# Graph network on one core: 49 lots of edges instead of 50, 14 of them beside the adjacency and 35 in the propagation

**Trace summary.** How to read it: one execution, slowest core, us unless ns; L and a number is a source line. 1 busy time by engine, 2 the same in 40 slices (tenths; PEclk the granted TensorE clock), 3 DMA queues, 4 the chain that set the end, 5 groups by cost and what they waited for, 6 DMA issues and landing times. The chain is left out here.

```text
span 4562.5 us, 106942 instructions
## 1 busy us (share of the span) xinstructions
PE 2812.2 (62%) x35621; PEld 2387.5 (52%) x35621; DVE 2634.6 (58%) x5273; ACT 1446.4 (32%) x4165; POOL 2456.1 (54%) x2136
## 2 busy tenths in 40 slices
PE   0155555556466467777777777787366666666663
PEld 0134433334344357666666666676366666666563
DVE  1566665667566454434344444443577777777777
ACT  0244433445343311111111111111055555555552
POOL 1167677777777645555545555555344444444442
PEclk9985555555555588888888888888677877787886
DMA  3533333434332277777777777787265555555553
GB/s 132 154 129 130 129 135 139 158 129 144 126 111 85 94 289 285 259 260 278 260 251 273 273 270 275 249 296 253 103 218 183 180 201 180 185 199 185 187 192 92
DMA packets 247355, 875.02 MB, mean 192 GB/s; under 512 B 95153, under 2 KB 168485, under 8 KB 202105
## 3 DMA queue, kind: packets, MB, share of 16 engines
q1 hardware_dynamic: 182969, 736.29, 45.5%
q10 hardware_dynamic: 8928, 93.15, 5.1%
q0 software_dynamic: 55264, 42.62, 3.2%
HBM read 673.63 MB, written 201.77 MB: 192 GB/s over the span
## 5 line engine op out<-in xcount | busy, mean ns | idle before, releaser
L693 POOL DMA_INDIRECT slot_table<-w_pay,w_slot x1700 | 1869.9, 1100 | 1245.8 <-issue 563.8
L1083 PE MATMUL pL<-p_parts,p_adj 128*128 128x144 bf16 x12250 | 1009.9, 244 | 410.9 <-issue 345.0
L1083 PEld LDWEIGHTS pL<-p_parts,p_adj 128*128 128x128 bf16 x12250 | 907.3, 107 | 504.7 <-issue 500.4
L954 PE MATMUL pA<-ohk,ohb 128*128 128x98 bf16 x3200 | 354.8, 272 | 590.8 <-ACT adj L978 328.5
L954 PEld LDWEIGHTS pA<-ohk,ohb 128*128 128x128 bf16 x3200 | 251.3, 129 | 714.4 <-ACT adj L978 391.0
L1436 ACT ACTIVATE h_all<-c_rows,c_ac 128x48 f32<-128x48 f32 x2401 | 561.0, 323 | 72.4 <-DVE c_ac L1408 72.4
L1316 POOL TENSOR_TENSOR c_msg<-c_msg 128x637 f32<-128x637 f32 x196 | 233.1, 1189 | 635.5 <-DVE c_msg L1375 635.5
L770 ACT ACTIVATE w_hid<-w_pH,b1c 96x512 f32<-96x512 f32 (+1 forms) x250 | 154.8, 619 | 1157.3 <-PE w_pH L728 596.4
L978 ACT ACTIVATE adj<-pA 128x392 bf16<-128x392 f32 x800 | 366.7, 495 | 440.4 <-remote 246.9
L850 DVE COPY w_pay<-w_meta 128x24 f32<-128x24 f32 (+1 forms) x250 | 50.3, 201 | 676.6 <-remote 352.8
L1511 PE MATMUL cG<-tabp,c_ohT 128*128 128x81 bf16 x7056 | 373.3, 221 | 39.1 <-issue 36.9
(11 more groups left out here) (247 smaller groups left out, 3422.6 us busy)
## 6 DMA issues: line engine op xcount, KB each, us to landing
p_adj<-adj_table SPq DMA_DIRECT2D x250, 1568.0 KB
c_lanes<-lane_table SPq DMA_DIRECT2D x150, 768.0 KB, 6.7
adj_table<-adj ACTq DMA_DIRECT2D x50, 1568.0 KB
c_rows<-slot_table SPq DMA_DIRECT2D x255, 255.0 KB, 4.7
slot_table<-zero SPq DMA_DIRECT2D x42, 1249.5 KB
c_lanes<-lane_table SPq DMA_DIRECT2D x50, 832.0 KB
w_attr<-in_edge_attr_dram SPq DMA_DIRECT2D x50, 680.0 KB
slot_table<-w_pay,w_slot POOLq DMA_INDIRECT x1700
```

What stands on the lines that cost most here:

```text
L693: pool.indirect_dma_start(slotT, bass.IndirectOffsetOnAxis(ap=slot[:, t:t + 1], axis=0), pay[:, t, :], None, bounds_check=SLOTS - 1, oob_i ...
L954: m = nc.tensor.matmul(pA[:, n % 2, j * KG:(j + 1) * KG], ohb[:, b % OB, g * (PT // 2) + j, :], ohk[:, b % OB, g * (PT // 2) + j, :])
L1083: x_ = nc.tensor.matmul(pL[:, half, o * H3:(o + 1) * H3], adj[:, q, n * P:(n + 1) * P], parts[:, n, :, :].rearrange("p t f -> p (t f)"), s ...
```

**Old kernel.**

| what | value |
|---|---|
| median of three runs | 4564.2 us |
| profiled execution, its time and span | 4564.1 us, span 4562.5 us |
| PE, DVE, POOL, ACT busy | 62%, 58%, 54%, 32% |
| scatters (L693) | 1700, 1869.9 us busy on POOL |
| propagation matmuls (L1083) | 12250, 1009.9 us busy on PE |
| adjacency matmuls (L954) | 3200, 354.8 us busy on PE |
| mean traffic | 192 GB/s |

**Task.**

```python
# layer 0: row = [src, loops], col = [dst, loops], w = dinv[row] * dinv[col]
def step(h, _):
    m = jax.ops.segment_sum(w[:, None] * h[row], col, num_segments=n)
    h = (1.0 - ALPHA) * m + ALPHA * x
    return (h, None)
h, _ = jax.lax.scan(step, x, None, length=K)          # K = 5
x = _layernorm(x + h, axis=-1)
# layer 1, on the new x = h
gate = jax.nn.silu(edge_attr @ W1.T + b1) @ W2.T + b2
ei = emb[atom_z[src]]
ej = emb[atom_z[dst]]
gate = gate + jnp.sum(ei * (ej @ adaptW.T), axis=-1, keepdims=True)
cw = jnp.where(distances < CUTOFF, 0.5 * (jnp.cos(jnp.pi * distances / CUTOFF) + 1.0), 0.0)
msg = gate * h[dst] * (cw * node_mult[dst])[:, None]
agg = jax.ops.segment_sum(msg, src, num_segments=N)
agg = agg / jnp.clip(jax.ops.segment_sum(node_mult[dst], src, num_segments=N), 1e-08, None)[:, None]
x = h + agg                                            # then norm, * gamma + beta
x = _layernorm(x_in + x, axis=-1)
```

**Patch.** Lots are cut out of the edge list at fixed places, every 4096 edges (32 x 128), whatever the destination blocks are. There are 49 of them, and the last one begins earlier, with its already treated edges marked as dropped. As a lot now holds edges of several destination blocks, ranks are taken within runs of equal destination block: a `go_on` mask stops the running sum at a change of block, a product with a row of labels (`labels`, `before`) picks the lanes to add, and `carry` takes the count over to the next lot. The adjacency has 11 turns of four blocks with one lot and 3 turns of two blocks with one lot; the propagation has 35 turns of seven blocks with one lot. The edge table is written as eight shifted copies in long runs, and the key table is the first of them. The table of block starts is gone, input loads move to other queues and stages, and the first norm is computed at the end of the propagation's block; what it multiplies is computed at the start of the convolution.

```diff
-        WT = 34
+        NWIN = 49
+        PROP = 35
+        W0 = NWIN - PROP
+        DOUBLE = ND // 2 - W0
+        WT = 32
...
+                        for n in range(SH):
+                            sp.dma_start(shifted[n, 0:E].rearrange("(p j) -> p j", p=SP_), key_sb[:, n * AL:n * AL + ST]).then_inc(s_edge, 16)
...
+                nc.vector.tensor_copy(rcol[:, :], repeated[:, bass.ds(w, 1)])
+                nc.vector.tensor_scalar(f_i[:, 4, :], f_i[:, 1, :], float(-(-65536 // DG)), None, ALU.mult)
+                step(nc.vector.tensor_copy(d_f[:, :], f_i[:, 1, :]))
+
+                step(nc.vector.tensor_scalar(diag[:, :], ident_b[:, :], d_f[:, 0:1], None, ALU.mult))
...
+                step(nc.vector.tensor_copy(cont[:, :, :], go_on[:, :].unsqueeze(1).to_broadcast([P, NB, WT])))
...
+                dve.wait_ge(s_lab, w + 1)
+                nc.vector.scalar_tensor_tensor(before[:, :], pR[:, P:2 * P], label[:, :], to_here[:, :], ALU.is_equal, ALU.mult)
+                step(nc.vector.tensor_tensor(firsts[:, :], carry[:, :], run[:, :, WT - 1], ALU.subtract))
+                step(nc.vector.scalar_tensor_tensor(tot[:, :], firsts[:, :], last_p[:, :], run[:, :, WT - 1], ALU.mult, ALU.add))
...
+                    dve.wait_ge(s_offb, w + 1)
+                    nc.vector.scalar_tensor_tensor(carry[:, :], off_b[:, :], whole[:, :], run[:, :, WT - 1], ALU.mult, ALU.add)
+                    step(nc.vector.tensor_tensor(rk[:, :, :], off_b[:, :].unsqueeze(2).to_broadcast([P, NB, WT]),
+                                                 same[:, :].unsqueeze(1).to_broadcast([P, NB, WT]), ALU.mult))
...
+                        with dve.Fori(0, DOUBLE) as w:
+                            for turn in range(2 * MARKS):
+                                one_hots(4 * w + turn // NBAT, turn % NBAT)
+                                if turn == 0:
+                                    win.fields(dve, w)
+                                if turn == 2:
+                                    win.counts(dve, w)
+                                if turn in (10, 12, 14):
+                                    win.ranks(dve, w, turn // 2 - 4)
+                                if turn >= 18 and turn % 4 == 2:
+                                    win.rows_out(dve, w, (turn - 18) // 4)
...
-            MD = 5
-            NM = ND // MD
+            MD = 7
+            NM = NB // MD
...
-            halves = [(0, 3), (3, 5)]
+            groups = [(0, 3), (3, 5), (5, 7)]
...
+                                pool.wait_ge(s_turn, (w - W0) * TURN + (16 + t * TURN // WT))
...
+                            win.fields(dve, w)
+                            win.counts(dve, w)
+                            for part in (1, 2, 3):
+                                win.ranks(dve, w, part)
+                            win.rows_out(dve, w, 0)
+                            update(it, D, step, 0)
+                            win.rows_out(dve, w, 1)
                             update(it, D, step, 1)
+                            win.rows_out(dve, w, 2)
+                            update(it, D, step, 2)
+                            win.rows_out(dve, w, 3)
```

More of the change, by code:

```diff
@@ L109, in gnn @@
         FAR = 8191
+        AHEAD = 2
         HALO = P - AL
-        WT = 34
+        SH = P // AL
+        ER = -(-E // P)
+        NT = emb.shape[0]
+        ZW = 10 * P
+        types_of = lambda g: (g * ZW, min((g + 1) * ZW, N))
+        WT = 32
         WE = WT * P
@@ L228, in _ @@
                     sp.wait_ge(s_load, LOADS)
+                @block.scalar
+                def _(act):
+                    edges_in(act)
                 @block.tensor
@@ L418, in _ @@
                         for q in range(2, NG):
                             sp.wait_ge(s_ohz, q - 1)
[L420 to L427, removed]
+                            types_in(sp, zt, q, s_zt)
@@ L616, in edge_windows @@
             pairs_of = lambda q: (chunks[q][1] - chunks[q][0]) // 2
-            assert WT % 2 == 0
+            assert WT % CT == 0 and len(chunks) % 2 == 0
             MC = len(chunks)
-            NW = 16
+            NW = 19
             kwin = sb("w_kwin", [P, WT], I32, c)
@@ L624, in edge_windows @@
             hid = sb("w_hid", [2 * H + 1, CT // 2, P], F32, c)
-            f_i = sb("w_fi", [P, 4, WT], I32, c)
+            f_i = sb("w_fi", [P, 5, WT], I32, c)
+            d_f = sb("w_df", [P, WT], F32, c)
+            base_e = sb("w_basee", [P, WT], F32, c)
+            same = sb("w_same", [P, WT], BF16, c)
+            diag = sb("w_diag", [P, P], BF16, c)
+            before = sb("w_before", [P, P], BF16, c)
+            label = sb("w_label", [P, 1], F32, c)
+            held = sb("w_held", [P, 1], F32, c)
+            whole = sb("w_whole", [P, 1], F32, c)
+            carry = sb("w_carry", [P, NB], F32, c)
+            firsts = sb("w_firsts", [P, NB], F32, c)
+            off_b = sb("w_offb", [P, NB], BF16, c)
+            dtop = sb("w_dtop", [P, 1], F32, c)
+            ahead = sb("w_ahead", [P, 1], F32, c)
             meta = sb("w_meta", [P, WT, 3], F32, c)
@@ L747, in pe_parts, with labels, act_offsets @@
                     transposes(pe, w, n)
+            def labels(pe, w):
+                pe.wait_ge(s_diag, w + 1)
+                nc.tensor.matmul(pR[:, P:2 * P], ones_w[:, :], diag[:, :]).then_inc(s_lab, 1)
             def offsets(pe, w):
                 pe.wait_ge(s_tot, w + 1)
-                nc.tensor.matmul(pR[:, 0:NB], above_b[:, :], tot[:, :]).then_inc(s_off, 1)
+                nc.tensor.matmul(pR[:, 0:NB], before[:, :], tot[:, :]).then_inc(s_off, 1)
+            def act_offsets(act, w):
+                act.wait_ge(s_off, w + 1)
+                nc.scalar.activation(off_b[:, :], pR[:, 0:NB], ACT.Copy).then_inc(s_offb, 1)
             def act_start(act):
@@ L881, in adjacency @@
                 with nc.Block() as block:
+                    MARKS = 2 * NBAT
                     @block.sync
                     def _(sp):
-                        FILLS = (ND + 2 - DG) // 2
-                        with sp.Fori(0, FILLS) as it:
-                            at_w = win.load_keys(sp, it)
-                            win.load_attr(sp, it, at_w)
-                            sp.wait_ge(s_zd, it * 32 + 16 * DG)
-                            sp.sem_inc(s_clear, 1)
-                            for n in range(2):
-                                sp.dma_start(stretch(2 * it + DG + n), zero[:, :].unsqueeze(1)).then_inc(s_zd, 16)
@@ L893, in _ @@
-                        sp.wait_ge(s_zd, FILLS * 32 + 16 * DG)
+                        at_zd = 16 * DG
+                        with sp.Fori(0, DOUBLE) as w:
+                            at_w = win.load_keys(sp, w)
+                            win.load_attr(sp, w, at_w)
+                            sp.wait_ge(s_zd, w * 64 + at_zd)
+                            sp.sem_inc(s_clear, 1)
+                            for n in range(4):
+                                sp.dma_start(stretch(4 * w + DG + n), zero[:, :].unsqueeze(1)).then_inc(s_zd, 16)
@@ new lines, in _ @@
+                        if FILLED > DOUBLE:
+                            with sp.Fori(DOUBLE, FILLED) as w:
+                                at_w = win.load_keys(sp, w)
+                                win.load_attr(sp, w, at_w)
+                                sp.wait_ge(s_zd, w * 32 + (at_zd + 32 * DOUBLE))
+                                sp.sem_inc(s_clear, 1)
+                                for n in range(2):
+                                    sp.dma_start(stretch(2 * w + (2 * DOUBLE + DG) + n), zero[:, :].unsqueeze(1)).then_inc(s_zd, 16)
@@ new lines, in _ @@
+                        with dve.Fori(DOUBLE, W0) as w:
+                            for turn in range(MARKS):
+                                one_hots(2 * w + 2 * DOUBLE + turn // NBAT, turn % NBAT)
+                                if turn == 0:
+                                    win.fields(dve, w)
+                                if turn == 3:
+                                    win.counts(dve, w)
+                                if 8 <= turn < 11:
+                                    win.ranks(dve, w, turn - 7)
+                                if 11 <= turn < 15:
+                                    win.rows_out(dve, w, turn - 11)
@@ L942, in _ @@
                         pe.sem_inc(s_grp, 2 * OB)
-                        with pe.Fori(0, ND // 2) as it:
-                            for u in range(2):
-                                D = 2 * it + u
-                                for b in range(NBAT):
-                                    pe.wait_ge(s_oh, D * NBAT + b + 1)
-                                    pe.sem_inc(s_turn, 1)
-                                    for g in range(2):
-                                        n = 2 * b + g
-                                        pe.wait_ge(s_ev, D * (2 * NBAT) + n + 1)
-                                        for j in range(PT // 2):
```

(110 more changed lines are left out.)

376 lines of the change are left out of this document (176 added, 200 removed).

**Estimate beforehand.** The prediction took scatters to pace the old adjacency, and TensorE (0.76) and DMA engines (0.75) to leave the propagation little room. It summed 4564 - 480 + 70 - 20 - 10 = 4124 us and predicted 4125, between 4030 and 4240.

**Outcome.** The kernel now needs 2.7% less time.

The kernel after takes 4455.5 us (median of nine runs, 4437.3 to 4464.2), a ratio of 0.973 to the kernel before (95% interval 0.9707 to 0.9751). The kernel before has a median of 4576.5 us in the ten runs that this ratio goes by. That is 2.7% faster, about 121 us, where the sum of the forecast had 440.

The account below looks back on a forecast made before the run.

Parts of the forecast that it names:

- the price of the propagation: Propagation: 35 turns of seven blocks with a lot were put at 1715 us, 70 more than before.
- a block is worth 5.7 us of a propagation turn: Propagation: with about 9 us for the lot's own TensorE work, a block costs 5.7 us, a seven-block turn about 49.
- the adjacency: Adjacency stage: eleven four-block turns of 66 us and three two-block turns of 50 take 876 us instead of 1360, 480 saved.
- the index stage: Index stage: long runs instead of 512-byte rows in the second table copy, held in the queue, save some 20 us.
- The norm inside the propagation: End of the propagation: computing the norm inside it saves barriers, about 10 us.
- The rival: Propagation: longer lot chain and scatters hold seven-block turns at 66 us, 2310 in all, kernel near 4740; slower given 0.03.

**Why the prediction was wrong.**

The direction was right, the size was not: 121 us of gain instead of about 440. One term of the sum failed, the price of the propagation. In what follows a lot is one window of edges with its 32 scatters (34 in the kernel before), and a turn is the stretch of the propagation that treats one lot and seven adjacency blocks (ten before).

**The main cause.** GpSimd's indirect scatters cost TensorE about 21 to 24 us per lot of edges in the propagation, with seven or with ten adjacency blocks in the turn, and the forecast had counted this price as that of the blocks. The change added ten lots there. With the scatters of the propagation left out, the changed kernel took 3729 us instead of 4456 and its turn of seven blocks 37.0 us instead of 57.8. The kernel before fell from 4619 us, its median on that chip, to 3991, and its turn of ten blocks from 65.7 to 41.6. With a GpSimd iota of 0.84 us for each scatter of 1.10 the turn was 38.9 us, so it is the scatters and hardly GpSimd's time.

**Failed: a block is worth 5.7 us of a propagation turn, so seven blocks and a lot take 49 us.** The prediction took 9 us for the lot and divided all the rest of the 65.9 us turn by its ten blocks. But 24.1 us of it were the price of the lot's scatters, which does not shrink with the blocks: it was 20.8 with seven. Put right, with the same 9 us: (65.7 - 24.1 - 9) / 10 = 3.3 us per block, which agrees with the 3.2 us that the 49 matmuls of a block take in the trace of the changed kernel, and 7 x 3.3 + 9 + 24.1 = 56 us per turn, about 1960 in 35 turns. The measured turn is 57.8 us, 2024 in all. That the two meet so well is partly luck: the price of the scatters in the new turn was 20.8, not 24.1, and the turn without them 37.0, not the 32 of 7 x 3.3 + 9, of which 2.1 us per turn are waits on VectorE, for labels and sums, and 1.3 a wait on the load of the edge attributes. The term was put at +70 us and measured +381; the 9 us for the lot were an assumption, and no run measured them alone.

How those 381 us divide: without any scatters the two propagations take 1039 and 1296 us, 257 apart. TensorE is busy for 1013 and 1148 of them, as ten more lots bring their matmuls, and idle for 26 and 148, of which 72 are waits for labels and sums and 45 for the edge attributes. The scatters add 604 us to the first and 727 to the second, 123 apart. So the scatters do not make up the whole increase. They are what hid it: they set the old turn so far above its matmuls that scaling it by blocks looked safe.

**The warning was in the trace of before.** TensorE was idle for 345 us ahead of its propagation matmuls with "issue" as the only reason, that is, no wait that the profile shows. The prediction read TensorE busy 0.76 and the DMA engines at 0.75 as leaving little room. With the scatters out both rose to 0.97, so neither had been the limit.

**Held: the adjacency.** Eleven turns of four blocks and three of two were put at 876 us, 480 less than before. They took 914 us, 443 less than the 1357 of before; the turns of four blocks took mostly 65 to 73 us against the 66 assumed.

**Too small: the index stage.** It was put at 20 us and gave 57. VectorE had waited 79 us for the node types in the kernel before (59 of it behind the key table's copy in the queue, the rest in two waits of 10 us between the groups). With two of the type loads ahead of it all, that wait is gone (a wait of 41 us for the gathers stands there now), and the gathers began at 86.7 us instead of 99.0. The excess of 37 us happens to make good the 37 that the adjacency lacked. The norm inside the propagation was put at 10 us. The step behind the propagation took 2 us more and the rest of the kernel 16 less; no run shows whether any of that is the norm's.

**The rival** said that every seven-block turn stays at 66 us because of the lot's chain and its scatters, with 4740 us (its own terms give 4124 + 2310 - 1715 = 4719). The turn came to 57.8 and so lay halfway between forecast and rival; it named the scatters, but as GpSimd's own time. The chain on VectorE is not what holds the turn at 57.8: without scatters the turn takes 37.0 us with the same chain in it.

**What breaks show.** An added iota of about 1 us ahead of every fourth scatter brought the ratio to the kernel before from 0.973 to 0.953. Work added to a third engine made the kernel faster. TensorE's unexplained idle time ahead of its adjacency matmuls fell from 417 to 254 us, but over all its work only from 440 to 383, and its waits for VectorE's labels and sums from 94 to 47; how the gain divides between the two is not shown. The slow pace of TensorE's matmuls sets in 3 to 6 us after the first scatter of an unbroken run and mostly ends within 1.5 to 2 us of the run's end.

**What stays open.** How the scatters hold up TensorE isn't shown. The slow pace starts in the middle of a block, between matmuls that wait for nothing. It may be that its instructions reach it slowly, but whether that is so, and whether they are fetched, decoded or passed on slowly, can't be told from the traces. Nor do the runs part GpSimd's own work on a scatter from the packets that the scatter sends, as both were left out together; the DMA engines were busy 0.06 in the stretch where matmuls came singly, so it is not the amount of traffic. Beside the adjacency no scatters were left out, so their price there is not measured; TensorE's "issue" time in that stage was 239 us with 25 lots and 142 with 14, about 10 us per lot in both. The Trainium skill says under "SBUF: two separate sides" in "SBUF — State Buffer" that TensorE never waits for another engine's port, and that only VectorE and GpSimd share one. By that rule scatters would cost TensorE nothing there; the 20.8 us per turn are measured, so either it does not cover this or the delay lies outside the SBUF ports. The Trainium skill's "Runtime: NRT & Kernel Launch" says under "Instruction fetch mechanics" that instructions are refilled in blocks by DMA. From 1700 to 3100 us the trace has no packet of an instruction queue, against 142 between 3300 and 4300 us in the convolution, where no scatters run; a refill by traced packets is therefore not what is late. Also open is why moving the labels' matmul from behind the fourth to behind the sixth quarter block of a turn took 82 us off TensorE's unexplained idle time (439 to 357) and 109 us off the kernel, though its waits for VectorE's labels and sums fell only from 98 to 89 us.

**To carry to other kernels.**

When a stage's turn is to be cut in another size, split its time into what goes with the blocks, what goes with the turn and what nothing explains, and check the first against the timeline (49 matmuls in 3.2 us, not 5.7). Idle time named "issue" on the engine that bounds a stage is not slack to be scaled away; look at what another engine does in the same microseconds. Indirect scatters next to a stream of small matmuls can have a price for the matmuls, in this propagation about 0.65 to 0.7 us per scatter, and leaving them out in one run is the quickest way to see it. The price sits in unbroken runs of them: here the first 3 us of a run cost next to nothing.

**What the runs showed of the hardware.**

A run of GpSimd's indirect DMAs, one each 1.28 us, brought TensorE from a matmul each 0.06 us to one each 0.7 or 1.4 us until the run paused. The slow pace took 1% or less of each of the first three microseconds of a run and 80 to 90% from the sixth on (73 to 87% in the kernel before). In the propagation the price was 24.1 us for 34 scatters and 20.8 for 32.

Not all of the price is idle time. Of the 727 us that the scatters cost the kernel after, TensorE is idle for 433 (581 instead of 148) and busy for 295 (1443 instead of 1148). TensorE's granted clock in the propagation was 0.79 with the scatters and 0.94 without in the kernel after, 0.85 and 0.98 in the kernel before. Adjacency matmuls followed each other every 0.062 us at the full clock and every 0.12 at the lower level; some 2900 came at the lower level with scatters and 900 without, so about 120 of the 295 us are an estimate of what the clock cost them. In the stretch below, where matmuls came singly, the clock fell to its lower level, 0.50 (1.2 GHz), and the matmuls behind it ran at that level. The stretch of the timeline above, by windows of 3 us in the kernel after (columns: span, PE, PEld, DVE, ACT and POOL busy, granted clock, DMA share, GB/s):

```profile
2009.00:2012.00 3.00, 0.73 (x4) 0.28 (x3) 2.32 (x8) 0.15 (x1) 2.09 (x4) 1.00 0.25 93
...
2015.00:2018.00 3.00, 0.73 (x4) 0.31 (x3) 0.00 (x0) 0.00 (x0) 2.39 (x3) 0.50 0.06 17
2018.00:2021.00 3.00, 1.30 (x12) 1.19 (x10) 0.00 (x0) 0.00 (x0) 0.09 (x1) 0.50 0.03 9
2021.00:2024.00 3.00, 3.00 (x12) 2.11 (x11) 0.00 (x0) 0.00 (x0) 1.95 (x2) 0.50 0.97 314
2024.00:2027.00 3.00, 3.00 (x23) 2.62 (x22) 0.67 (x2) 0.68 (x1) 0.82 (x1) 0.50 0.58 239
```

From 2015 to 2018 us GpSimd is busy for 2.39 of 3 us, TensorE starts four matmuls, VectorE and ScalarE do nothing and the DMA engines are at 0.06: everything but GpSimd waits for TensorE's turn. When TensorE is busy throughout again, from 2021 us, its clock is still at 0.50; from 2027 to 2030 it is 0.90.
